# Late softmax sums moved from VectorE to GpSimd, and context copies from ScalarE to VectorE, in a two-layer transformer kernel

### Which function is being tuned?

```python
def _mha(xq, xkv, Win, bi, Wout, bout, nh):
    b, sq, h = xq.shape
    sk = xkv.shape[1]
    hd = h // nh
    q = (xq @ Win[:, :h] + bi[:h]).reshape(b, sq, nh, hd).transpose(0, 2, 1, 3)
    k = (xkv @ Win[:, h:2 * h] + bi[h:2 * h]).reshape(b, sk, nh, hd).transpose(0, 2, 1, 3)
    v = (xkv @ Win[:, 2 * h:] + bi[2 * h:]).reshape(b, sk, nh, hd).transpose(0, 2, 1, 3)
    scores = jnp.einsum('bhqd,bhkd->bhqk', q, k) / jnp.sqrt(jnp.asarray(hd, q.dtype))
    probs = jax.nn.softmax(scores, axis=-1)
    ctx = jnp.einsum('bhqk,bhkd->bhqd', probs, v)
    return ctx.transpose(0, 2, 1, 3).reshape(b, sq, h) @ Wout + bout
...
causal_ctx = _mha(hidden_states, hidden_states, ca_Win, ca_bin, ca_Wout, ca_bout, CAUSAL_HEADS)
ctx = ctx * (1.0 - CAUSAL_W) + causal_ctx * CAUSAL_W
meta_ctx = _mha(ctx, ctx, mc_Win, mc_bin, mc_Wout, mc_bout, META_HEADS)
ctx = ctx * (1.0 - META_W) + meta_ctx * META_W
return ctx @ Wo + bo
```

### What was edited?

`add_late`, the addition of the late exponentials, is issued by GpSimd instead of VectorE, with a wait for `den_ready` ahead of the first of a head. `take_context`, the copy of 64x1024 of `acc` from PSUM, is done by VectorE instead of ScalarE, ahead of the tests of step 1. The waits that only ordered the two engines fall away. No arithmetic is added or dropped.

```diff
@@ -2544,8 +2544,6 @@
                     n, plan = now.n, plans[now.before[0]]
                     counts["unit"] = Count(plan.units_before(n))
                     for s, (h, t, fresh, old, units, _) in enumerate(plan.steps(now)):
-                        if t == Packed.CONTEXT_AT and not (now.first and h < 2):
-                            take_context(h, n * MH + h - 2)
                         wait(act, pv_done, n * STEPS + s - 1)
                         if fresh:
                             exponent(h, t, n * MH + h)
@@ -2562,12 +2560,6 @@
                                 act.wait_ge(split_done, n * MH + 2 + 2 * half)
                                 take_raw(now.next[0], name, half)
 
-                def take_context(h, number):
-                    if not isinstance(number, int) or number > 1:
-                        act.wait_ge(head_ready, number - 1)
-                    act.wait_ge(pv_done, number * BLOCK + ST)
-                    act.activation(context[own(h), :], acc[own(h), :], ACT.Copy).then_inc(context_ready, 1)
-
                 def take_values(half):
                     act.activation(v_raw[:, 4 * half:4 * half + 4, :].rearrange("p t n -> p (t n)"), take_unit()[:, :], ACT.Copy).then_inc(unit_used, 1)
 
@@ -2591,7 +2583,6 @@
                 take_raw(0, "q", 1)
                 take_raw(0, "k", 1)
                 take_both(act, turn)
-                take_context(MH - 1, ALL_HEADS - 1)
 
             @block.gpsimd
             def _(pool):
@@ -2610,6 +2601,15 @@
                 def place_values(h):
                     pool.tensor_copy(v[:, :, h, :], v_raw[:, :, h * MHD:(h + 1) * MHD]).then_inc(v_ready, 1)
 
+                def add_late(h, t, used, number):
+
+                    if t > BLOCK + 1:
+                        pool.wait_ge(late_added, ADDS * number + t - BLOCK - 1)
+                    pool.wait_ge(unit_used, used)
+                    pool.nop(nofuse=True)
+                    left = probs[h % 2][(t - 1) % RING] if t == BLOCK + 1 else sum_late
+                    pool.tensor_tensor(sum_late[:, :], left[:, :], probs[h % 2][t % RING][:, :], ALU.add).then_inc(late_added, 1)
+
                 def bias_rows(sequence):
                     pool.wait_ge(x1_in, sequence * 16 + 16)
                     pool.nop(nofuse=True)
@@ -2621,6 +2621,10 @@
                         ahead = fresh and not (last and h >= 2)
                         if t == 0 and ahead:
                             split_head((h + 2) % MH, n * MH + h + 2)
+                        if t > 0 and old:
+                            if t == 1:
+                                wait(pool, den_ready, n * MH + h - 1)
+                            add_late((h - 1) % MH, t + BLOCK, plan.exps(now, s)[1], n * MH + h - 1)
                         if t == BLOCK - 1 and ahead:
                             if h == 2:
                                 pool.wait_ge(unit_used, plan.unit(now, ("v", 1)))
@@ -2669,6 +2673,10 @@
                     wait(dve, max_out, number * 16)
                     dve.tensor_copy(neg_maxT[:, :], tile[0:ST, 0:P]).then_inc(test_used, 1)
 
+                def take_context(h, number):
+                    dve.wait_ge(pv_done, number * BLOCK + ST)
+                    dve.tensor_copy(context[own(h), :], acc[own(h), :]).then_inc(context_ready, 1)
+
                 def take_denominators(number):
                     tile = take_test()
                     wait(dve, den_out, number * 16)
@@ -2683,14 +2691,6 @@
                     left = probs[h % 2][(t - 1) % RING] if t == 1 else sum_early[h % 2]
                     dve.tensor_tensor(sum_early[h % 2][:, :], left[:, :], probs[h % 2][t % RING][:, :], ALU.add).then_inc(early_added, 1)
 
-                def add_late(h, t, used, number):
-
-                    if t > BLOCK + 1:
-                        dve.wait_ge(late_added, ADDS * number + t - BLOCK - 1)
-                    dve.wait_ge(unit_used, used)
-                    left = probs[h % 2][(t - 1) % RING] if t == BLOCK + 1 else sum_late
-                    dve.tensor_tensor(sum_late[:, :], left[:, :], probs[h % 2][t % RING][:, :], ALU.add).then_inc(late_added, 1)
-
                 def invert(number):
                     dve.wait_ge(den_in, number * 16 + 16)
                     dve.tensor_tensor(den[:, 0, :], den[:, 0, :], den[:, 1, :], ALU.add)
@@ -2700,7 +2700,6 @@
                 def normalise(h, number, a):
 
                     dve.wait_ge(rden_in, number * 16 + 16)
-                    dve.wait_ge(context_ready, number + 1)
                     dve.scalar_tensor_tensor(heads[own(h), h // 2, :], context[own(h), :], WEIGHT[a], rden[own(h), :], ALU.mult, ALU.mult).then_inc(head_ready, 1)
 
                 def do_test(n, before, kind, x, y):
@@ -2734,6 +2733,8 @@
                         has_den = not (first and h < 2)
                         if t == Packed.ROWS_AT and fresh and not (last and h + 1 == MH):
                             maxima_joined()
+                        if t == Packed.CONTEXT_AT and has_den:
+                            take_context(h, number - 2)
                         if t == 0 and fresh and not (last and h >= 2):
                             high_parts((h + 2) % MH, plan.units_before(n) if h == 0 else plan.exps(now, s - 1)[1])
                         for x in tests:
@@ -2742,8 +2743,6 @@
                             invert(number - 2)
                         if fresh and t > 0:
                             add_early(h, t, plan.exps(now, s)[0], number)
-                        if old and t > 0:
-                            add_late((h - 1) % MH, t + BLOCK, plan.exps(now, s)[1], number - 1)
                         if t == Packed.NORMAL_AT and not (first and h < 3):
                             normalise((h - 3) % MH, number - 3, now.attention if h == 3 else now.before[0])
 
@@ -2772,6 +2771,7 @@
                 take_both(dve, turn)
                 END = ALL_HEADS - 1
                 normalise(MH - 2, END - 1, 1)
+                take_context(MH - 1, END)
                 do_test(2 * BATCH, (1, BATCH - 1), "den", -1, 0)
                 invert(END)
                 normalise(MH - 1, END, 1)
```

### What does the profiler show before the change?

The page is one execution under the profiler, slowest core; times in us unless marked ns, Lnnn a source line. Parts: engine busy times, 40 slices in busy tenths (PEclk is TensorE's granted clock), DMA queues, the critical chain, the costliest instruction groups (busy, mean ns, idle before and its releaser), DMA issues. The chain is left out here.

```text
span 3691.2 us, 45117 instructions
## 1 busy us (share of the span) xinstructions
PE 3013.8 (82%) x14970; PEld 1709.3 (46%) x14971; DVE 2372.3 (64%) x3826; ACT 1326.5 (36%) x1575; POOL 856.8 (23%) x530
## 2 busy tenths in 40 slices
PE   7814888845998996798799899896999999998986
PEld 4402677645998995122223222221444444444443
DVE  4567676545666664677677676783676666676673
ACT  2100211121443432155455455454343344343331
POOL 1200566512554443010110111000211111121110
PEclk9855899957999998599999899997999999999998
DMA  3100343351222223403303312301010011011011
GB/s 118 69 30 6 79 90 81 52 191 59 51 57 76 56 33 68 72 12 60 67 9 55 69 37 28 59 5 49 12 33 16 35 44 44 10 56 55 6 44 58
DMA packets 121862, 189.35 MB, mean 51 GB/s; under 512 B 35453, under 2 KB 85650, under 8 KB 115280
## 3 DMA queue, kind: packets, MB, share of 16 engines
q1 hardware_dynamic: 94960, 152.80, 16.1%
q0 software_dynamic: 26752, 34.64, 5.9%
HBM read 124.65 MB, written 61.08 MB: 50 GB/s over the span
## 5 line engine op out<-in xcount | busy, mean ns | idle before, releaser
L2015 DVE TENSOR_REDUCE main_neg_max_half<-main_test 128x1 f32<-128x512 f32 x1024 | 652.1, 685 | 235.8 <-PE main_test L1838 222.0
L1945 ACT ACTIVATE main_probs<-main_score 128x1024 f32<-128x1024 f32 x512 | 501.0, 1022 | 433.9 <-PE main_score L1853 433.4
L1838 PE MATMUL main_test<-main_k_stack,main_q_stack 96*128 96x512 bf16 x1024 | 385.9, 409 | 112.5 <-DVE main_neg_max_half L2015 70.0
L2541 ACT ACTIVATE packed_probs<-packed_score 128x1024 f32<-128x1024 f32 x256 | 262.3, 1024 | 443.7 <-PE packed_score L2424 440.6
L2660 DVE TENSOR_REDUCE packed_neg_max_half<-packed_test 128x1 f32<-128x512 f32 x512 | 332.3, 686 | 96.1 <-PE packed_test L2405 88.1
L1853 PE MATMUL main_score<-main_q_stack,main_k_stack 98*128 98x512 bf16 x1024 | 311.8, 388 | 19.8 <-ACT main_mod L1929 6.0
L1838 PEld LDWEIGHTS main_test<-main_k_stack,main_q_stack 96*128 96x128 bf16 x1024 | 85.8, 98 | 520.0 <-DVE main_neg_max_half L2015 460.7
L1865 PE MATMUL main_acc<-main_probs,main_v 128*32 128x512 f32 x2048 | 279.6, 615 | 5.9 <-DVE main_context L2007 4.3
L2405 PE MATMUL packed_test<-packed_k_a,packed_q_a 128*128 128x512 f32 x512 | 213.2, 457 | 84.3 <-DVE packed_neg_max_half L2660 63.0
L2436 PE MATMUL packed_acc<-packed_probs,packed_v 128*64 128x512 f32 x1024 | 260.5, 616 | 0.0
L2605 POOL TENSOR_TENSOR packed_q_a<-packed_raw_q,packed_q_a 64x1024 fp32r<-64x1024 f32 x32 | 75.9, 2372 | 680.3 <-ACT packed_k_a L2581 679.5
(11 more groups left out here) (398 smaller groups left out, 6418.4 us busy)
## 6 DMA issues: line engine op xcount, KB each, us to landing
keep_ffn_w_raw<-in_l_w SPq DMA_DIRECT2D x16, 1024.0 KB, 6.0
keep_ffn_w_raw<-in_l_w SPq DMA_DIRECT2D x24, 512.0 KB, 4.5
main_q_stack<-scratch_q_parts SPq DMA_DIRECT2D x48, 256.0 KB, 9.9
main_k_stack<-scratch_k_parts SPq DMA_DIRECT2D x48, 256.0 KB, 19.3
packed_rden<-scratch_rden SPq DMA_DIRECT2D x32, 256.0 KB, 3.5
scratch_q_parts<-main_parts SPq DMA_DIRECT2D x8, 768.0 KB, 4.0
scratch_k_parts<-main_parts SPq DMA_DIRECT2D x8, 768.0 KB, 6.0
scratch_xn<-linattn_xn SPq DMA_DIRECT2D x4, 1024.0 KB, 6.6
```

What stands on the lines that cost most here:

```text
L1838: pe.matmul(take_test()[:, :], q_stack[0:STACK, h, t * P:(t + 1) * P], k_stack[0:STACK, h, chunk_at(chunk)], start=True, stop=True).then_i ...
L1945: act.activation(probs[t % 2][j][:, :], take_unit()[:, :], ACT.Exp).then_inc(unit_used, 1)
L2015: dve.tensor_reduce(neg_max_half[:, x // QC, x % QC:x % QC + 1], take_test()[:, :], AX.X, ALU.max, negate=True).then_inc(test_used, 1)
L2541: act.activation(probs[h % 2][t % RING][:, :], take_unit()[:, :], ACT.Exp).then_inc(unit_used, 1)
```

### What were the times without the change?

| what | before |
|---|---|
| time, median of 3 runs | 3696.61 us (3692.97 to 3712.87) |
| profiled execution: its time, its span | 3692.97 us, 3691.2 us |
| TensorE (PE) busy | 3013.8 us, 82% |
| VectorE (DVE) busy | 2372.3 us, 64% |
| ScalarE (ACT) busy | 1326.5 us, 36% |
| GpSimd (POOL) busy | 856.8 us, 23% |
| 2760 to 2880 us, in the last stage: PE, DVE, ACT, POOL busy | 110.02, 79.61, 46.95, 21.07 of 120 us |
| granted TensorE clock there | 1.00 |

### What was predicted before the run?

The prediction took TensorE, waiting for VectorE's reductions to free its buffers, to set the last stage's pace. Sum: 3696.6 - 42 (waits saved) + 1.2 (end) = 3656 us, range 3628 to 3705 us.

### Faster or slower?

Slower: a run takes 1.3% more time than it did.

The changed kernel takes 3753.11 us (median of 4 runs, 3744.79 to 3757.66) against 3703.88 us (median of 4 runs, 3692.97 to 3712.87) of the kernel before: a ratio of 1.0132, 95% interval 1.0093 to 1.0171. It is slower by about 49 us.

What follows compares the result with a forecast made beforehand.

Steps and rivals of the forecast that it cites:

- That TensorE waits for VectorE's reductions, and that relief of VectorE is worth time: Last stage: TensorE stood still 59.2 us in 47 waits for VectorE's maximum reductions; nearly all of it within reach.
- That the context copy is nearly free on VectorE, at about 1.2 us: Last stage: 32 copies of about 1.2 us come where VectorE waits for the denominators' product anyway, so cost little.
- That an addition takes GpSimd 2.3 us and GpSimd is far from full: Last stage: about 2.3 us per moved addition, three in a block of four steps, with 4.7 us of splitting.
- That a quarter to a third of the gain is lost to the overlap, leaving 42 us: Last stage: GpSimd work overlapping VectorE's additions loses a quarter to a third of the gain, leaving 42 us.
- The rival that the prediction named: Every early addition meets GpSimd's: 1.1 us more in 96 steps, half on the path, about 3750 us; slower overall 0.11.
- The tail: Kernel's end: the 6.6 us wait for the last late sum goes, but the last context copy adds 1.2 us.

### Why was the prediction wrong: an overlap that was seen and priced at a fifth?

**The main cause.** The change made the kernel 1.3% slower because its 96 additions on GpSimd (2.36 us each) often start just before VectorE's own additions from SBUF, and VectorE then stands still until GpSimd's addition ends. VectorE's early additions grew from 129.8 to 206.8 us and its additions of denominators from 7.8 to 49.5 us. TensorE waited 27.2 us longer for VectorE's reductions, and behind many of these waits its clock fell. With the same additions on GpSimd, but started only when VectorE was past its own additions and casts, the kernel took 3645.75 us, 1.6% less than the kernel before.

**That TensorE waits for VectorE's reductions, and that relief of VectorE is worth time.** Right. With the late additions left out the kernel gained 1.0%, with them placed clear of VectorE's work 1.6%; in the latter TensorE's waits for the reductions fell from 59.2 to 14.2 us.

**That the context copy is nearly free on VectorE, at about 1.2 us.** Right: 1222 ns each, and the copy moved alone gave a ratio of 1.0002. VectorE's wait for the accumulation and the denominators' product covers it.

**That an addition takes GpSimd 2.3 us and GpSimd is far from full.** Right: 2.36 us, GpSimd 29% busy over the span.

**That a quarter to a third of the gain is lost to the overlap, leaving 42 us.** This step failed: the size of the term was wrong, and some of the operations that pay were missing from it. The trace before had the price: an early addition that began during a GpSimd subtraction took 2.73 us in place of 1.22 and ended 1.1 us after it. The prediction read this as a wait for GpSimd to end and still put the whole loss at some 17 us (59 - 42). Between the changed kernel and the same kernel without the late additions lie 2.3% of the time, about 85 us; with fills of a constant in place of the additions, 98 us.

The count of the meetings was missing. 47 of the 96 early additions met a late addition (18 of 64 at 3.0 us on average, 29 of 32 at 3.1 us). It is not that both engines wait for the same signal: GpSimd started 0.14 us behind the late exponential, VectorE's addition needs the early one, and VectorE was idle before only one of the 96. It came from its reductions, in 42 of the 47 meetings 0.2 to 0.4 us after GpSimd had started. All in all the early additions took 77.0 us more than before. The 41.7 us more of the denominators' additions were in no term of the sum, and no reason was given for that: 22 of 32 met a late addition, and an operation of 0.16 us that stands still waits out what is left of the other's 2.4 us, whatever its own length (2.15 us in 19 of them).

Beside these two, four casts took 9.4 us more, but met no late addition. Two, at 4.99 us, met GpSimd's addition of the bias, which in the kernel before had met early additions; TensorE's two longest waits, of 6.5 us, come behind them. The other two, at 1.09 us, met its placing of the values. Together VectorE took 77.0 + 41.7 + 9.4 = 128.1 us more, against the 117.4 us of additions that it gave away.

The rival that the prediction named, that every early addition meets GpSimd's and costs about 1.1 us a step net, named the right mechanism. That its 3750 us came so near to the measured 3753 us is in part luck, for the make-up was another: half of the meetings, but more kinds of operation that pay, and the clock.

**The clock.** It was in no term either. TensorE's waits did not become more, but longer (up to 6.5 us), and after 19 of them the accumulation, with the clock granted at 0.5 where it was looked at, took 2.9 to 3.7 us in place of 1.94; in the kernel before this came after three. The accumulations grew by 20.2 us in all, against 47 us for the whole stage. Nine other waits, of 1.6 to 2.7 us, were followed by no fall, and what decides that is open. With the additions placed clear of VectorE's work no wait for the reductions was over 1.0 us, and the accumulations took 256.0 us in place of 280.7.

**The tail.** Its terms were small and right in kind: the wait for the last late sum fell from 6.6 us to 0.18, the time from the last accumulation to the end grew from 45.9 to 47.3 us, by 1.4 us for 1.2 foretold. But the copy, which the prediction named, is at most half of that: with the copy moved alone this stretch took 46.5 us, with the additions moved alone 46.6 us, each in one profiled execution.

The Trainium skill, in "SBUF — State Buffer", section "Who interferes with whom", states the mechanism: GpSimd's only SBUF ports are VectorE's second pair; a VectorE instruction with two SBUF inputs contends with a GpSimd one that reads SBUF and "not with one that only writes it", one in a two-port mode, as a cast can be, contends as well, and whoever comes second blocks for the whole instruction. The runs agree: early additions took 3.05 us on average against 1.22 where they met a late addition, and 1.22 beside fills; casts of 0.68 us took 2.86 beside the additions that were started later and up to 1.19 beside fills; and reductions from PSUM took 0.69 us in all runs. By that rule every early addition that starts within GpSimd's 2.36 us ends behind it, which is the rival above; the 46 that did so here all ended 1.1 us behind it.

### What carries over to other kernels?

Before work goes to an idle engine, look for one overlap of the two engines in the trace, and multiply what it shows by the number of meetings that the new schedule makes. In a schedule that repeats, a meeting repeats too (68 of the 96 moved additions met one of VectorE's here), and the shortest operation that meets waits as long as the others do. In this kernel the place for GpSimd's additions was under VectorE's reductions from PSUM, and waits on semaphores put them there: with them, and with the values placed before the third addition of a head, 1.3% slower became 1.6% faster. And a wait of 2 us costs TensorE more than 2 us when the granted clock falls behind it.

### What did the runs show of the hardware beyond what was expected?

- An addition of 128x8, 0.16 us alone, took 2.15 us in 19 meetings with GpSimd's 128x1024 additions, and 3.12 us beside its addition of the bias (128x2048): what stands still is the instruction, whatever it moves.
- With 96 pairs of fills on GpSimd (0.95 us each for 128x1024) VectorE's two-input additions were not slowed by them (1217 ns), but casts of q that met a fill were, from 0.69 to up to 1.19 us. The casts of k slowed from 683 to 885 ns on average beside GpSimd's placing of the values, a copy.
- Behind 19 waits of 1.7 to 6.5 us TensorE's accumulations took 2.9 to 3.7 us, with the clock granted at 0.5 where it was looked at; behind nine others, of 1.6 to 2.7 us, they kept their 1.94 us, at 1.00 where it was looked at. In the runs where no wait for the reductions was over 1.3 us the accumulations stayed at 255 to 256 us in all, 25 us below the changed kernel.
